# A decoder layer on one core: transposed sums, smaller send-back groups and ScalarE weighting in the last stage

### What does this kernel compute?

```python
def _layernorm(x, axis=-1, eps=1e-05): ...
# cross attention: attended = (attn @ v) / sum, then the output product and the gate
attended = attended @ Wout.T + b_out
gate = sigmoid(attended @ Wgate.T + b_gate)
x = _layernorm(x + gate * attended + (1.0 - gate) * x)
# experts: 1792 rows, 8 experts, 2 per row, capacity 280
topv, topi = top_k(softmax(x @ w_router + b_router), 2)
...
h = gelu(einsum('ecd,edf->ecf', buf, w1) + b1, approximate=False)
out = einsum('ecf,efd->ecd', h, w2) + b2
y = w[first] * out[first] + w[second] * out[second]   # weights divided by their sum
x = _layernorm(x + y)
```

### What does the change do?

The sums are turned by transpositions in place of products with a slice of the identity, each into 128 columns of which the next one overwrites nine. The experts' results are turned, copied and sent back in ten groups of two blocks in place of five groups of four, and VectorE copies a group after the expert that completes it, not one expert later. The second expert's picked rows are multiplied by their weights on ScalarE; VectorE multiplies and adds the first expert's and then adds the second's in one instruction a group.

```diff
@@ gpsimd
-            for n in range(NQ // 4):
-                pool.wait_ge(back_made, n + 1)
+            for n in range(NQ // 2):
+                pool.wait_ge(back_made, n // 2 + 1)
                 pool.wait_ge(zT_out, n + 1)
-                for j in range(4 * n, 4 * n + 4):
+                for j in range(2 * n, 2 * n + 2):
                     pool.indirect_dma_start(
...
@@ tensor
                 for l in range(2 * VH):
-
-                    cols = 128 - VW
-                    first = VW * (l % 2)
-                    mm = pe.matmul(psum[0:TP, t % 2, l * 128:l * 128 + cols], o[:, t, l, :],
-                                   ident[:, first:first + cols], start=True, stop=True)
+                    at = 128 * l - VW * (l % 2)
+                    mm = pe.transpose(psum[0:TP, t % 2, at:at + 128], o[:, t, l, :], ident)
...
-                while whole > 0 and turned < NQ and (turned // 4 + 1) * 4 * TP <= whole * CAP:
-                    n = turned // 4
+                while whole > 0 and turned < NQ and (turned + 2) * TP <= whole * CAP:
+                    n = turned // 2
                     if n >= 2:
                         pe.wait_ge(zT_out, n - 1)
-                    for j in range(4):
+                    for j in range(2):
...
-                    turned += 4
+                    turned += 2
@@ scalar
+            def weighted(n):
+                act.wait_ge(got[n], 16 * TOPK)
+                for t in range(4 * n, 4 * n + 4):
+                    act.activation(picked[:, 1, t, :], picked[:, 1, t, :], ACT.Copy, scale=wk[:, 1, t:t + 1])\
+                       .then_inc(second_weighted, 1)
+
+            act.wait_ge(weights_made, 1)
+            weighted(0)
             for n in range(4):
+                if n < 3:
+                    weighted(n + 1)
                 act.wait_ge(std_in, 2 + n)
                 act.activation(rstd[:, 0, 4 * n:4 * n + 4], rstd[:, 0, 4 * n:4 * n + 4], ACT.Sqrt).then_inc(std_out, 1)
@@ vector
             def rows_out(n):
                 dve.wait_ge(zT_made, n + 1)
-                dve.tensor_copy(xb[:, 4 * n:4 * n + 4, 0:D],
-                                psum[0:TP, 6 + n % 2, 0:512].rearrange("p (t d) -> p t d", t=4)).then_inc(zT_out, 1)
+                dve.tensor_copy(xb[:, 2 * n:2 * n + 2, 0:D],
+                                psum[0:TP, 6 + n % 2, 0:2 * D].rearrange("p (t d) -> p t d", t=2)).then_inc(zT_out, 1)
...
-                while done < NQ // 4 and (done + 1) * 4 * TP <= (e - 1) * CAP:
+                while done < NQ // 2 and (done + 1) * 2 * TP <= e * CAP:
...
                 dve.wait_ge(got[n], 16 * TOPK)
-                for c in range(TOPK):
-                    for t in tiles:
-                        own.mark(dve.scalar_tensor_tensor(out=y[:, t, :], in0=picked[:, c, t, :],
-                                                          scalar=wk[:, c, t:t + 1],
-                                                          in1=x2[:, t, :] if c == 0 else y[:, t, :],
-                                                          op0=ALU.mult, op1=ALU.add))
-                    own.settle()
+                for t in tiles:
+                    own.mark(dve.scalar_tensor_tensor(out=y[:, t, :], in0=picked[:, 0, t, :], scalar=wk[:, 0, t:t + 1],
+                                                      in1=x2[:, t, :], op0=ALU.mult, op1=ALU.add))
+                own.settle()
+                dve.wait_ge(second_weighted, 4 * (n + 1))
+                own.link(dve.tensor_tensor(four(y, n), four(y, n), picked[:, 1, 4 * n:4 * n + 4, :], ALU.add))
```

More of the change, by code:

```diff
@@ L1297, in mix_and_experts @@
         fin, stored = k.sem("c_fin"), k.sem("c_stored")
+        weights_made, second_weighted = k.sem("c_weights_made"), k.sem("c_second_weighted")
         block = ctx.enter_context(nc.Block())
@@ L1591, in _ @@
             own.link(dve.reciprocal(col[:, 0, :], col[:, 1, :]))
-            own.link(dve.tensor_tensor(wk[:], wk[:], strided(col[:, 0, :], [[0, TOPK], [1, NT]]), ALU.mult))
+            dve.tensor_tensor(wk[:], wk[:], strided(col[:, 0, :], [[0, TOPK], [1, NT]]), ALU.mult)\
+               .then_inc(weights_made, 1)
+            dve.wait_ge(weights_made, 1)
             def expert_out(e):
@@ L1611, in _ @@
                 expert_out(e)
-                while done < NQ // 4 and (done + 1) * 4 * TP <= (e - 1) * CAP:
+                while done < NQ // 2 and (done + 1) * 2 * TP <= e * CAP:
                     rows_out(done)
                     done += 1
-            for n in range(done, NQ // 4):
+            for n in range(done, NQ // 2):
                 rows_out(n)
```

### What did one profiled run look like?

One profiled execution on the slowest core, in us unless ns is written; L12 is line 12 of the kernel. 1 busy time (PEld: TensorE's weight loads), 2 busy tenths in 40 slices (PEclk: granted clock), 3 DMA queues, 4 the chain that ended last, 5 costly groups with the idle time before them and its releaser, 6 DMA issues. The chain is left out here.

```text
span 1215.9 us, 32634 instructions
## 1 busy us (share of the span) xinstructions
PE 980.8 (81%) x11068; PEld 719.6 (59%) x11068; DVE 781.5 (64%) x1926; ACT 841.0 (69%) x1384; POOL 726.9 (60%) x783
## 2 busy tenths in 40 slices
PE   6974478989999999999999999999999977630660
PEld 4543146667666776766767776676676766630540
DVE  6453377777777777777777777777777731660015
ACT  5633348888888888888888888888888753220322
POOL 6531367667777767777776777777677730117150
PEclk9885569999999999999999999999999997855785
DMA  6102545666666666666666666666665654701114
GB/s 205 53 16 42 94 106 138 160 170 173 168 176 163 165 156 174 170 169 172 164 162 160 175 170 169 171 160 167 159 178 143 151 146 159 236 5 33 40 32 97
DMA packets 85961, 168.55 MB, mean 139 GB/s; under 512 B 25706, under 2 KB 49690, under 8 KB 85400
## 3 DMA queue, kind: packets, MB, share of 16 engines
q1 hardware_dynamic: 83672, 164.67, 53.1%
q0 software_dynamic: 1664, 2.31, 0.7%
q10 hardware_dynamic: 576, 0.92, 0.2%
HBM read 80.50 MB, written 13.95 MB: 78 GB/s over the span
## 5 line engine op out<-in xcount | busy, mean ns | idle before, releaser
L1128 DVE TENSOR_REDUCE b_mx<-psum 128x1 f32<-128x500 f32 x672 | 442.7, 674 | 190.2 <-PE psum L1026 183.8
L1086 ACT ACTIVATE b_prob<-psum 125x896 f32<-125x896 f32 x384 | 352.2, 918 | 100.2 <-PE psum L978 99.9
L1026 PE MATMUL psum<-b_khi,b_qmax 128*128 128x500 f32 x672 | 287.7, 447 | 20.2 <-DVE b_mx L1128 10.8
L978 PE MATMUL psum<-b_qstack,b_stack 123*125 123x224 f32 x1536 | 251.5, 286 | 7.9 <-DMA b_qstack<-bias_nodes 3.7
L978 PEld LDWEIGHTS psum<-b_qstack,b_stack 123*125 123x125 f32 x1536 | 211.5, 189 | 56.5 <-issue 37.1
L961 PEld LDWEIGHTS psum<-b_prob,cross_vx 125*32 125x32 f32 x6144 | 141.4, 110 | 90.9 <-issue 86.5
L961 PE MATMUL psum<-b_prob,cross_vx 125*32 125x112 f32 x6144 | 188.7, 263 | 1.0 <-ACT b_o L1069 0.5
L1195 POOL TENSOR_TENSOR b_kt<-b_kt,tab 128x500 f32<-128x500 f32 x96 | 120.9, 1259 | 100.3 <-DVE b_kt L1136 100.3
L209 ACT ACTIVATE xin<-xin,ctx_shift,ctx_rstd 125x128 f32<-125x128 f32 x384 | 172.9, 487 | 4.2 <-POOL ctx_shift L201 4.2
L1188 POOL TENSOR_TENSOR b_qstack<-b_qs,ct 96x896 fp32r<-96x896 f32 x96 | 159.9, 1679 | 0.0
L1026 PEld LDWEIGHTS psum<-b_khi,b_qmax 128*128 128x128 f32 x672 | 125.3, 195 | 52.0 <-DVE b_mx L1128 45.7
(11 more groups left out here) (195 smaller groups left out, 1028.4 us busy)
## 6 DMA issues: line engine op xcount, KB each, us to landing
b_stack<-b_khi SPq DMA_DIRECT2D x256, 187.5 KB, 3.0
b_qstack<-bias_nodes SPq DMA_DIRECT2D x384, 91.0 KB
xin<-ctx_in SPq DMA_DIRECT2D x96, 256.0 KB, 2.8
b_stack<-b_klo SPq DMA_DIRECT2D x128, 187.5 KB, 3.5
c_w<-w SPq DMA_DIRECT2D x2, 2048.0 KB, 11.9
o_sums<-b_o SPq DMA_DIRECT2D x16, 224.0 KB, 2.5
c_o<-o_sums SPq DMA_DIRECT2D x4, 896.0 KB, 7.6
b_qs<-xq_split SPq DMA_DIRECT2D x96, 28.0 KB, 1.9
```

What stands on the lines that cost most here:

```text
L978: mm = pe.matmul(psum[0:CH, 2 * (c % 2) + g // 2, GC * (g % 2):GC * (g % 2 + 1)], stack[0:97 + 2 * HAT, n % 2, g, c * CH:(c + 1) * CH], qs ...
L1026: pe.matmul(psum[:, BK + (seq(0, n) * NU + j) % 2, 0:KB], qmax[:, n % 2, :, :].rearrange("p h q -> p (h q)")[:, 128 * m:128 * (m + 1)], kh ...
L1086: act.activation(prob[:, c % 4, :].rearrange("p (a c) -> p a c", a=2), psum[0:CH, 2 * (c % 2):2 * (c % 2) + 2, 0:HALF], ACT.Exp).then_inc( ...
L1128: dve.tensor_reduce(mx[:, m, r:r + 1], psum[:, BK + (seq(0, n) * NU + j) % 2, 0:KB], AX.X, ALU.max)\
```

### How fast was the old version?

| what | value |
|---|---|
| time, median of 3 runs | 1218.28 us (1217.87 to 1222.14) |
| profiled execution: its own time, its span | 1217.66 us, 1215.9 us |
| busy share of the span: PE, DVE, ACT, POOL | 81%, 64%, 69%, 60% |
| last stage, sums loaded until the end | 1022.0 to 1215.9 us |
| granted clock 1026 to 1030 us, 1030 to 1032, 1032 to 1043 | 0.50, 0.96, 1.00 |
| granted clock 1135 to 1174 us (experts) | 0.90 |
| ScalarE's last activation ends | about 1212.9 us |

### Did it help?

The edit saved 0.77% of the run time.

| | kernel before | changed kernel |
|---|---|---|
| first comparison, median (lowest to highest), 8 runs each | 1219.58 us (1217.87 to 1222.14) | 1213.28 us (1205.23 to 1217.76) |
| ratio, 95% interval | | 0.9923 (0.9899 to 0.9947) |
| second comparison, 29 and 6 runs | 1221.55 us (1210.52 to 1228.67) | 1210.12 us (1206.37 to 1211.99) |
| ratio, 95% interval | | 0.9902 (0.9870 to 0.9934) |
| profiled executions, time (span) | 1217.66 us (1215.9) | 1213.32 us (1211.5), then 1208.26 us (1206.4) |

By these ratios the change is worth 9.4 us and 12.0 us; the intervals overlap. The ratio 0.9923 is the one on record, but the medians beside it give 0.9948 (6.3 us) and the means of the same executions 0.9936 (7.8 us), so from the first comparison alone the size stays loose; for the second, the medians (0.9906) and the recorded ratio nearly agree.

A forecast was written before the change was run, and what follows sets the result against it. The prediction took the last stage's chain of waits that ends last as the bound, with nothing touched elsewhere. Gains of 4.5 (turning), 5.8 (sending back) and 1.2 us (final sums) make 11.5: 1218.3 - 11.5 = 1206.8 us, range 1203.8 to 1210.5.

The forecast's parts named there:

- Turning: Last stage, turning of the sums: one-pass transpositions let VectorE's 0.6 us a tile set the pace, not 0.88; saves 4.5 us.
- Sending back: Last stage, GpSimd's issues: with pairs copied one expert sooner, only six blocks remain after the last transpositions; 5.8 us gained.
- Final sums: Last stage: one addition of about 0.65 us replaces four of 1.14 us, less waits for ScalarE's weightings; 1.2 us in all.
- The clock as the way to lose: Expert products: pausing TensorE keeps clock 0.50, loses the gains, ScalarE's finishing delayed; about 1221 us; within 0.5%: 0.05, slower: 0.02.
- The level: Whole kernel's absolute time after the change: 1206.8 us predicted, range 1203.8 to 1210.5; faster by over 0.5%: 0.93.
- 1218.3 - 11.5: Last step of the forecast: the three last-stage gains, 11.5 us, taken from 1218.3 us to give 1206.8 us.

### Why the forecast of the gain was right and its level was not

The changed kernel is faster because its last stage, from the load of cross attention's sums to the end, takes 10 us less (193.9 us before, 183.5 and 184.2 us after), and more than half of that comes from sending the experts' rows back sooner: with that part alone, the stretch from the first expert product to the last send-back issue fell from 47.98 to 42.20 us, 5.8 us with the first product records taken out of both. The other two parts are the turning (4.5 us) and the final sums (1.5 us). Worked out part by part they make 11.8 us where 11.5 was forecast, but the last stage as a whole gained less, 10.4 and 9.7 us in the two traces of the changed kernel. In the first the three pieces fell by 11.3 us and the stretches between them grew by 1.0 us; in the second they fell by 9.7 us, with the turning and the first products slower there.

- **Turning, said to give 4.5 us: the sum right, its terms not.** Three traces with transpositions took 12.13, 12.13 and 12.83 us (mean 12.36), five without 16.39, 16.19, 17.40, 17.28 and 17.19 us (mean 16.89); 4.5 us between the means. The work went from two records a product to one, as forecast. The forecast had VectorE set the pace of 0.6 us a tile for twelve tiles (3.3 us) and added 1.2 us for the first tiles at granted clock 0.50. In the first trace of the changed kernel the twelve tiles ran at 0.67 us each, because VectorE still waited about 0.25 us before every second tile, and gave 2.5 us; the first four gave 1.7 us. One error stands against the other, which is luck.
- **Sending back, said to give 5.8 us: right.** Without the first 16 product records the stretch was 42.30 to 42.35 us in three kernels with the old form and 36.53 to 36.54 us in three traces with the new. Before, GpSimd, at 1.25 us a block, ran its last sixteen without a pause, so the queue was behind when the last expert ended, and the last issue came 14.6 us after VectorE took up that expert's results; now six issues follow, and it comes after 8.5 us. Copying early but in fours left eight and no backlog: 11.5 us, 3.1 us gained. Pairs copied late shortened this tail too (10.8 us), but TensorE waited for free banks and the last expert ended 2.4 us later, so only 1.4 us was gained. The two edits need each other: 3.1 + 1.4 falls short of 5.8.
- **Final sums, said to give 1.2 us: right, a little small.** 19.12 us became 17.59 us. Four weightings on ScalarE take 1.28 us, not the 1.65 us assumed from its finishing activations, which carry a bias vector beside the scale.
- **The clock as the way to lose: not seen.** It was said that TensorE, pausing at each tile, would keep the clock of 0.50 into the expert products. While the clock was 0.50, a tile's four transpositions took about 0.83 us (14 in 2.90 us), longer than VectorE's 0.55 us, and the profile shows no pause of TensorE between them; the pauses came after the rise to 1.0, and the clock stayed there until the transpositions ended. Of the spread between 12.13 and 12.83 us, 0.7 us at most can be laid to the clock. The first 16 product records took 5.89, 6.87 and 5.94 us with transpositions and 5.63, 5.67, 6.42, 6.35 and 6.13 us without, so no effect on the experts stands out; a small one is not excluded.
- **The level, 1206.8 us with at most 1210.5: too low in the first comparison,** whose median was 1213.28 us, and inside the range in the second (1210.12 us). The weak step is the last one, "1218.3 - 11.5": it took the other 1022 us of the program as constant, and the median of three executions as its level. In the traces of eight executions that untouched code ended anywhere from 1019.48 to 1028.25 us, 5.8 us apart for the same changed kernel. Over 29 further executions the kernel before had a median of 1221.55 us, 3.3 us above the three. In the first trace of the changed kernel the untouched part was 6.0 us longer, which hid more than half of the last stage's 10.4 us. The factor forecast, 1206.8 / 1218.3 = 0.9906, lies within both intervals on record (0.9899 to 0.9947 and 0.9870 to 0.9934), though below the quotient of the first comparison's own medians, 0.9948.

That the change does not lengthen the untouched part is borne out by four traces of one chip: with each part alone and with all three, the load of the sums started at 1019.5 to 1023.2 us. The kernel before alone spread over 1210.52 to 1228.67 us in its 29 executions there. Two late starts, 1027.4 and 1028.3 us, belong to the kernels with pairs copied late and with fours copied early, which ran on another chip, and the chip of the first trace (1028.0 us) is not on record; so a difference between chips is a rival that no run settles.

The traces show where in the untouched part the time varies. The first of its stores of sums came at 245.6 to 255.4 us; from there to the fourteenth, a stretch run at a granted clock of 1.00, all eight took 687.5 to 688.5 us; from there to the load of the sums they took 83.2 to 88.5 us. In the first stretch the clock changes between its two levels, and in the last too, except in the shortest trace of it (83.2 us), where it was 1.00 from 960 to 1019 us. In the 29 executions the time goes with the clock's mean over the span: the seven with 0.895 or less took 1223.3 to 1228.7 us, the five with 0.904 or more 1210.5 to 1221.0 us. But the clock is not shown to be the whole cause. In 0 to 240 us it was 0.77 in the trace with the load at 1028.02 us and 0.82 in the one with 1019.48 us, yet 0.81 in the kernel with pairs copied late, whose load started at 1027.43 us and whose clock in 990 to 1019 us was 0.94. What decides the clock from one execution to the next was not tested. The Trainium skill's "TensorE: Matmul & The Clock Gate", Part 1, says that the chip's watch over activity runs freely and does not restart with a kernel, so that the change of clock falls differently from run to run; the traces agree in so far as the same program had different clocks, but none shows that this is the reason.

### What carries over to other kernels?

Where an effect is a few microseconds of a program that varies by more, cut the traces at instructions that all versions share and compare the pieces; here pieces run at the full clock repeated within 0.1 us (the final sums took 17.58 to 17.59 us in three traces) while whole times spread over 18 us. Pieces that hold a stretch at the lower clock do not repeat so well: the old turning took 16.2 to 17.4 us. Forecast a ratio, and give the absolute time a range that holds the spread of the untouched code, which three close executions do not show. For a serial queue behind a pipeline, count the items that the program lets start only after the last producer, and make sure that both the size of a hand-over and the moment of its copy let the queue run empty before that.

### What did the runs show of the hardware?

TensorE's clock rose to full while it did nothing but transpositions. The windows view of the changed kernel's first trace, where only the 64 transpositions run until 1044 us:

```profile
1028.00:1036.00 8.00, 2.90 (x14) 2.50 (x15) 3.38 (x6) 0.00 (x0) 0.00 (x0) 0.59 0.86 301
1036.00:1044.00 8.00, 6.97 (x49) 4.87 (x47) 6.37 (x24) 0.00 (x0) 0.00 (x0) 0.98 1.15 285
```

The clock goes from 0.50 to 1.0 (1.2 to 2.4 GHz) with no product in the stretch. Before the rise TensorE had no pause between its transpositions (busy 2.90 of the 2.90 us from 1033.1 to 1036.0 us, clock 0.50); afterwards it had (6.50 of the 7.40 us from 1037.0 to 1044.4 us, clock 1.00), and the clock stayed up. The other two traces with transpositions show the same rise. The Trainium skill's "TensorE: Matmul & The Clock Gate", Part 4, says that transpositions do not bring the clock to its upper level in the one kernel it names; this trace differs, for transpositions of 4-byte values, and the measurement decides.

On ScalarE, copies of 112 x 128 elements with a scale vector took 387 ns on average, and activations of the same size with scale and bias vectors 481 ns, 94 ns more. The two also differ in the function (Copy and Identity), so that the whole difference belongs to the second vector is not shown.
